# A cross attention with joined keys and masks, and a mixture of experts whose rows are gathered by one-hot lists

### Which function is being tuned?

```python
# B, S, D = 8, 256, 128; 16 heads of 64; context of 64 keys per batch
def _L3_xattn_ref(x, context, context_mask, g1, b1, g2, b2, Wq, Wkv, Wo, bo):
    xn = layer_norm(x, g1, b1)
    cn = layer_norm(context, g2, b2)
    q = xn @ Wq
    k_in, v_in = jnp.split(xn @ Wkv, 2, axis=-1)
    k_c, v_c = jnp.split(cn @ Wkv, 2, axis=-1)
    k = jnp.concatenate([k_c, k_in], axis=1)
    v = jnp.concatenate([v_c, v_in], axis=1)
    ...
    sim = jnp.einsum('bhid,bhjd->bhij', q * scale, k)
    sim = jnp.where(cm[:, None, None, :], sim, mask_value)
    sim = jnp.where(causal[None, None], mask_value, sim)
    out = jnp.einsum('bhij,bhjd->bhid', jax.nn.softmax(sim, axis=-1), v)
    ...
    return out @ Wo + bo

def _L3_ffn_ref(x, Wr, W1, W2):                 # 2048 rows, 8 experts, F = 512
    cap = max(math.ceil(t * CAPACITY_FACTOR / E), 1)          # 256
    probs = jax.nn.softmax(xf @ Wr, axis=-1)
    eidx = jnp.argmax(probs, axis=-1)
    rank = ...                                  # place among the rows of its expert
    keep = rank < cap
    xe = xf[dispatch]                           # the kept rows of each expert
    h = jnp.maximum(jnp.einsum('ecd,edf->ecf', xe, W1), 0.0)
    ye = jnp.einsum('ecf,efd->ecd', h, W2)
    ye = ye * (pe * valid.astype(ye.dtype))[:, :, None]
    y = jnp.zeros((t, d)).at[dispatch.reshape(-1)].add(ye.reshape(E * cap, d))

x = x + _L3_xattn_ref(_layernorm(x), ...)
x = x + _L3_ffn_ref(_layernorm(x), ...)
```

### What does the change do?

In the cross attention the normalised rows and the normalised context of a batch lie side by side in one tile (128 rows, 64 context keys, 128 rows), so that one matmul a head pair makes all 320 keys. The order of the keys is now first tile, context, second tile. A fence of 320 columns holds triangle, hidden keys, triangle; each query tile adds one piece of 192 columns of it instead of one triangle of 128 and one mask of 64. The exponentials go into a tile of the same layout, and the stage's first normalisation, the fence and the clearing of the context values are put in another order.

```diff
+    W = 128 + SC
...
-        self.xnT = st.sb("xnT", [128, S])
+        self.xc = st.sb("xc", [128, QT, self.W])
...
-        self.P = [st.sb(f"p{i}", [128, 2, K]) for i in range(self.PR)]
+        self.P = [st.sb(f"p{i}", [128, 2, QT, self.W]) for i in range(self.PR)]
...
+    def fenced(self, qt):
+        return slice(self.keys_of(qt) - self.W, self.keys_of(qt))
...
-            wk = w("k")[:, c * 128:c * 128 + 128]
-            pe.matmul(T.bank(k)[:, 0:SC], wk, self.cnT[:, c0, :], start=True, stop=True)
-            pe.matmul(T.bank(k)[:, SC:K], wk, xnT[:, :], start=True, stop=True).then_inc(T.full(k), 1)
+            pe.matmul(T.bank(k)[:, 0:K], w("k")[:, c * 128:c * 128 + 128],
+                      xc[:, :, :].rearrange("p t k -> p (t k)")[:, 0:K], start=True, stop=True).then_inc(T.full(k), 1)
...
-                    so = self.scores[:, j * 512:j * 512 + n]
-                    pe.matmul(so[:, n - 128:n], g["identb"][:, :], g["tri"][:, :], start=False, stop=False)
-                for j in range(2):
-                    mm = pe.matmul(self.scores[:, j * 512:j * 512 + SC], g["onesb"][:, :], g["hide"][:, c0, :],
+                    so = self.scores[:, j * 512:j * 512 + 512]
+                    mm = pe.matmul(so[:, self.fenced(qt)], g["identb"][:, :], self.fence[:, c0, self.fenced(qt)],
                                    start=False, stop=True)
...
-                    e = act.activation(self.P[m][:, hh, 0:n], self.scores[:, hh * 512:hh * 512 + n], ACT.Exp,
+                    e = act.activation(self.P[m][:, hh, :, :].rearrange("p t k -> p (t k)")[:, 0:n], self.scores[:, hh * 512:hh * 512 + n], ACT.Exp,
...
+        v.tensor_copy(self.xc[:, 0, 128:self.W], self.cnT[:, c0, :]).then_inc(self.ctx_in, 1)
...
+            for ln in lanes:
+                ln.nrm.pool(pool, 0)
             pool.wait_ge(cstep, CT + 1)
             pool.tensor_tensor(crstd[:, :], cveps[:, :], chalf[:, :], ALU.pow).then_inc(cstep, 1)
             for ln in lanes:
-                ln.nrm.pool(pool, 0)
+                ln.nrm2.pool(pool, 0)
+            for k in (0, 128 + SC):
+                pool.tensor_copy(fence[:, :, k:k + 128], g["tri"][:, :].unsqueeze(1).to_broadcast([128, B, 128]))\
+                    .then_inc(fenced, 1)
+            pool.tensor_copy(fence[:, :, 128:128 + SC], g["hide"][:, :, :]).then_inc(fenced, 1)
             for ln in lanes:
-                ln.nrm2.pool(pool, 0)
+                pool.memset(ln.vc[:, :, :], 0.0).then_inc(ln.v_set, 1)
...
```

```diff
+    xrows = nc.dram_tensor("l3f_rows", [ALL, 2 * D], F32, kind="Internal").ap()
+    done = nc.dram_tensor("l3f_done", [ALL, D], F32, kind="Internal").ap()
...
+            def weights(e):
+                sp.dma_start(w1[e][:, :], W1[e, :, :]).then_inc(w_in[e], 16)
+                sp.dma_start(w2[e][:, :, :], W2[e, :, :].rearrange("(c p) d -> p c d", p=128)).then_inc(w_in[e], 16)
+
+            sp.dma_start(xrows[:, 0:D].rearrange("(t p) d -> p t d", p=128), x[:, 0:NT, :]).then_inc(x_out, 16)
+            weights(0)
+            sp.wait_ge(xn_dve, NT // 2)
+            sp.wait_ge(xn_act, NT // 2)
+            sp.dma_start(xrows[:, D:2 * D].rearrange("(t p) d -> p t d", p=128), xn[:, :, :]).then_inc(xn_out, 16)
+            sp.dma_start(done.rearrange("(t p) d -> p t d", p=128), x[:, 0:NT, :]).then_inc(filled, 16)
+            for e in range(1, E):
+                weights(e)
+            sp.wait_ge(stored, 16 * TILES)
+            sp.wait_ge(filled, 16)
+            sp.wait_ge(y_done, TILES)
+            sp.dma_start(x[:, 0:NT, :], done.rearrange("(t p) d -> p t d", p=128)).then_inc(x_back, 16)
...
+            def gather(e):
+                for j in range(ST * e, ST * e + ST):
+                    pool.indirect_dma_start(xs[j][:, :], None, xrows, bass.IndirectOffsetOnAxis(ap=from_u[:, j:j + 1], axis=0))\
+                        .then_inc(x_in[e], 16)
+
+            def scatter(e):
+                for j in range(ST * e, ST * e + ST):
+                    pool.wait_ge(y_done, j + 1)
+                    pool.indirect_dma_start(done, bass.IndirectOffsetOnAxis(ap=to_u[:, j:j + 1], axis=0), y[j][:, :], None,
+                                            bounds_check=ALL - 1, oob_is_err=False).then_inc(stored, 16)
+
+            AHEAD = 3
+            pool.wait_ge(x_out, 16)
+            pool.wait_ge(xn_out, 16)
+            pool.wait_ge(listed, 2)
+            for e in range(AHEAD):
+                gather(e)
+            pool.wait_ge(filled, 16)
+            for e in range(E):
+                if e + AHEAD < E:
+                    gather(e + AHEAD)
+                scatter(e)
...
+            for t in range(NT):
+                pe.wait_ge(here_done, t // (NT // 2) + 1)
+                mm = pe.matmul(lps[:, 0:PARTS * TILES].rearrange("p (c j) -> p c j", c=PARTS), here[:, t, :],
+                               parted[:, :, t, :], start=(t == 0), stop=(t == NT - 1))
+            mm.then_inc(list_full, 1)
...
+            turn_rows(0)
+            for e in range(E + 1):
+                if e < E:
+                    up(e)
+                if e + 1 < E:
+                    turn_rows(e + 1)
+                if e:
...
+            v.scalar_tensor_tensor(tile_of[:, :], first[:, :], float(ST), gone[:, :], ALU.mult, ALU.add).then_inc(rt, 1)
+            v.wait_ge(rt, 14)
+            v.tensor_tensor(there[:, :, :], tile_of[:, :].unsqueeze(2).to_broadcast([128, NT, TILES]),
+                            jrow[:, :].unsqueeze(1).to_broadcast([128, NT, TILES]), ALU.is_equal).then_inc(there_done, 1)
+            for i, ts in enumerate(halves):
+                v.tensor_tensor(here[:, ts, :], row_of[:, ts].unsqueeze(2).to_broadcast([128, NT // 2, 128]),
+                                lane[:, :].unsqueeze(1).to_broadcast([128, NT // 2, 128]), ALU.is_equal).then_inc(here_done, 1)
+            v.wait_ge(there_done, 1)
+            v.wait_ge(split, 7)
+            v.tensor_tensor(parted[:, 1:PARTS, :, :], there[:, :, :].unsqueeze(1).to_broadcast([128, PARTS - 1, NT, TILES]),
+                            carried[:, :, :].unsqueeze(3).to_broadcast([128, PARTS - 1, NT, TILES]), ALU.mult)\
+                .then_inc(carried_done, 1)
...
+            v.wait_ge(list_full, 1)
+            in_row, in_tile, high, middle, low = (lps[:, c * TILES:c * TILES + TILES] for c in range(PARTS))
+            v.tensor_scalar(code[:, :], in_tile, 128.0, -128.0, ALU.mult, ALU.add).then_inc(lists, 1)
+            v.tensor_scalar(empty[:, :], in_tile, 0.0, NOWHERE, ALU.is_equal, ALU.mult).then_inc(lists, 1)
+            v.wait_ge(lists, 1)
+            v.tensor_tensor(code[:, :], code[:, :], in_row, ALU.add).then_inc(lists, 1)
+            v.wait_ge(lists, 3)
+            v.tensor_scalar(from_u[:, :], code[:, :], 0.0, None, ALU.max).then_inc(listed, 1)
+            v.tensor_tensor(to_u[:, :], code[:, :], empty[:, :], ALU.add).then_inc(listed, 1)
...
+                v.wait_ge(y_full, e + 1)
+                v.wait_ge(x_in[e], 16 * ST)
+                for t in range(ST):
+                    j = ST * e + t
+                    v.scalar_tensor_tensor(y[j][:, :], yps[e % 2][:, t * D:t * D + D], wv[:, j:j + 1], xs[j][:, 0:D],
+                                           ALU.mult, ALU.add).then_inc(y_done, 1)
```

More of the change, by code:

```diff
@@ L2769, with __init__ @@
     OUT = I0 + 4 * NP
[L2771 to L2772 removed]
+    def __init__(self, st, lane, lanes, g, w, cnT, fence):
+        self.g, self.w, self.cnT, self.fence = g, w, cnT, fence
         NP, K = self.NP, self.K
@@ L3088, in L3_xattn @@
     cnT = st.sb("cnT", [128, B, SC])
+    fence = st.sb("fence", [128, B, L3_xattn_lane.K], BF16)
     raw_in, half_set = st.sem("raw_in"), st.sem("half_set")
+    fenced = st.sem("fenced")
     cstep, cfilled, cn_done = st.sem("cstep"), st.sem("cfilled"), st.sem("cn_done")
-    lanes = [L3_xattn_lane(st, n, LANES, g, w, cnT) for n in range(LANES)]
+    lanes = [L3_xattn_lane(st, n, LANES, g, w, cnT, fence) for n in range(LANES)]
     cps = lanes[0].scores
@@ L3140, in _ @@
             v.wait_ge(loaded, 16)
+            for ln in lanes:
+                ln.nrm.take_moments(v, 0)
             v.wait_ge(raw_in, 16)
@@ L3149, in _ @@
             v.tensor_scalar(cveps[:, :], cmv[:, :, 1], EPS, None, ALU.add).then_inc(cstep, 1)
+            for ln in lanes:
+                ln.nrm.norm_rows(v, 0)
+            for ln in lanes:
+                ln.nrm2.take_moments(v, 0)
             v.wait_ge(cstep, CT + 2)
@@ L3195, in L3_ffn @@
-    prob = st.sb("prob", [128, NT])
-    hot = st.sb("hot", [128, NT, E])
+    stats, mv = st.sb("stats", [128, NT, 6]), st.sb("mv", [128, NT, 2])
+    half, veps, rstd, nb = (st.sb(n, [128, NT]) for n in ("half", "veps", "rstd", "nb"))
+    xn = st.sb("xn", [128, NT, D])
+    xnT = st.sb("xnT", [128, ALL])
+    work, cand, hot = (st.sb(n, [128, NT, E]) for n in ("work", "cand", "hot"))
     hotb = st.sb("hotb", [128, NT, E], BF16)
     below_b = st.sb("below_b", [128, 128], BF16)
-    rank = st.sb("rank", [128, NT])
```

(149 more changed lines are left out.)

261 lines of the change are left out of this document (76 added, 185 removed).

### Where does the old version spend its time?

One profiled execution on the slowest core, in us unless ns is written; L12 is line 12 of the kernel. 1 busy time (PEld: TensorE's weight loads), 2 busy tenths in 40 slices (PEclk: granted clock), 3 DMA queues, 4 the chain that ended last, 5 costly groups with the idle time before them and its releaser, 6 DMA issues. The chain is left out here.

```text
span 2530.4 us, 42115 instructions
## 1 busy us (share of the span) xinstructions
PE 1982.7 (78%) x13174; PEld 1350.3 (53%) x13174; DVE 1640.1 (65%) x4360; ACT 1062.9 (42%) x2667; POOL 943.5 (37%) x1388
## 2 busy tenths in 40 slices
PE   5996589997588538999995476767996999999732
PEld 2554358886564215656652243554664665666532
DVE  5774757776788886666659888766763446464611
ACT  2663445554334224464463433322443545445310
POOL 3550246664301105544444321213663325252422
PEclk7998689999899758999997688887998999999867
DMA  1003311111300000000000000000000000000121
GB/s 37 1 2 153 139 29 20 21 20 15 145 1 0 0 0 1 1 0 0 0 1 0 0 1 0 0 0 1 1 2 5 1 1 0 0 0 0 50 61 54
DMA packets 34066, 48.54 MB, mean 19 GB/s; under 512 B 3488, under 2 KB 29222, under 8 KB 33296
## 3 DMA queue, kind: packets, MB, share of 16 engines
q1 hardware_dynamic: 23872, 38.63, 4.4%
q0 software_dynamic: 7888, 7.22, 1.8%
q10 hardware_dynamic: 2176, 1.05, 0.1%
HBM read 37.95 MB, written 9.01 MB: 19 GB/s over the span
## 5 line engine op out<-in xcount | busy, mean ns | idle before, releaser
L2980 ACT ACTIVATE l3x_lane_p<-l3x_lane_s,l3x_lane_nmax 128x192 f32<-128x192 f32 (+1 forms) x256 | 119.0, 470 | 114.3 <-DVE l3x_lane_nmax L3037 114.3
L337 POOL TENSOR_TENSOR l2a_lane_p<-l2a_lane_p,l2a_lane_weight 128x512 f32<-128x512 f32 (+1 forms) x128 | 105.8, 827 | 110.9 <-DVE l2a_lane_weight L673 107.8
L2826 POOL TENSOR_TENSOR l3x_lane_pc<-l3x_lane_p,l3x_lane_rec 128x128 f32<-128x128 f32 x128 | 51.1, 399 | 256.7 <-DVE l3x_lane_rec L3044 255.3
L573 ACT ACTIVATE l2a_lane_p<-l2a_lane_r,l2a_lane_nmax 128x128 f32<-128x128 f32 (+1 forms) x256 | 106.1, 428 | 45.4 <-DVE l2a_lane_nmax L661 45.3
L435 PE MATMUL l2a_lane_r<-l2a_lane_kbd,l2a_lane_q 128*128 128x256 f32 (+1 forms) x256 | 109.4, 512 | 0.0
L2827 POOL TENSOR_TENSOR l3x_lane_p<-l3x_lane_p,l3x_lane_rec 128x512 f32<-128x512 f32 (+1 forms) x128 | 105.7, 826 | 0.0
L1153 DVE TENSOR_REDUCE l0a_nmax<-l0a_first 128x2 f32<-128x512 f32 x128 | 82.5, 687 | 35.0 <-PE l0a_first L943 33.1
L3037 DVE TENSOR_REDUCE l3x_lane_nmax<-l3x_lane_s 128x2 f32<-128x640 f32 (+1 forms) x128 | 87.9, 687 | 24.9 <-PE l3x_lane_s L2892 24.2
L2886 PE MATMUL l3x_lane_s<-l3x_lane_k,l3x_lane_q 64*128 64x320 f32 (+1 forms) x512 | 89.9, 428 | 8.8 <-ACT l3x_lane_p L2980 8.5
L943 PE MATMUL l0a_first<-l0a_km,l0a_q 32*128 32x512 f32 x256 | 90.5, 704 | 0.8 <-DVE l0a_nmax L1153 0.8
L393 PE MATMUL l2a_lane_r<-l2a_lane_xnT,L_attn_weights 128*128 128x256 f32 x384 | 90.5, 391 | 0.0
(11 more groups left out here) (802 smaller groups left out, 6009.7 us busy)
## 6 DMA issues: line engine op xcount, KB each, us to landing
L_ffn_weights<-L_ffn SPq DMA_DIRECT2D x1, 13435.0 KB, 36.0
l3f_w<-L_ffn_W SPq DMA_DIRECT2D x16, 256.0 KB, 4.2
L_attn_weights<-L_attn SPq DMA_DIRECT2D x1, 2449.0 KB, 11.0
L_xattn_weights<-L_xattn SPq DMA_DIRECT2D x1, 2114.0 KB, 19.7
L_ffn_weights<-L_ffn SPq DMA_DIRECT2D x16, 128.0 KB, 3.8
l0f_rows<-l0f_act SPq DMA_DIRECT2D x1, 1056.0 KB, 6.3
l0f_rowv<-L_ffn SPq DMA_DIRECT2D x1, 1024.0 KB, 4.8
l0f_acc<-sb_x SPq DMA_DIRECT2D x1, 1024.0 KB, 5.4
```

Of the source, the lines that this page charges most:

```text
L337: pool.tensor_tensor(P[:, :, 0:n], P[:, :, 0:n], by[:, i % self.PR, :].unsqueeze(2).to_broadcast([128, 2, n]), ALU.mult).then_inc(self.p_d ...
L573: e = act.activation(self.P[m][:, hh, 0:n], R.bank(k)[:, hh * S:hh * S + n], ACT.Exp, bias=self.nmax[:, m, hh:hh + 1], accum_out=self.sums ...
L2980: e = act.activation(self.P[m][:, hh, 0:n], self.scores[:, hh * 512:hh * 512 + n], ACT.Exp, bias=self.nmax[:, m, hh:hh + 1], accum_out=sel ...
```

### How long did it take before?

| what | before |
|---|---|
| median time, three runs (2532.01 to 2539.28) | 2538.42 us |
| the profiled execution's own time | 2532.22 us |
| its span | 2530.4 us |
| TensorE, VectorE, ScalarE, GpSimd busy, share of the span | 78%, 65%, 42%, 37% |
| cross attention, 2200 to 2260 us: TensorE, VectorE, ScalarE, GpSimd busy | 57.81, 36.89, 35.46, 32.90 us |
| mixture, 2417 to 2443 us: TensorE, GpSimd busy | 0.99, 15.71 us |
| mixture, 2443 to 2494 us: TensorE, GpSimd busy | 34.83, 0.00 us |
| mixture, 2494 to 2530 us: TensorE, GpSimd busy | 0.00, 15.17 us |
| a transfer of 1024 KB from x to DRAM in another stage, issue to landing | 5.4 us |

### What was predicted before the run?

The prediction took TensorE to bound the cross attention and a chain, not a full engine, to bound the mixture. Gains of 30 and 46 us gave 2538 - 30 - 46 = 2462 us, between 2436 and 2492.

### Faster or slower?

Change in run time: -2.6%.

The changed kernel takes 2472.03 us (median of four runs, 2469.62 to 2480.91) against 2538.85 us before, there too of four runs; the ratio is 0.9743, with a 95% interval of 0.9717 to 0.9768. The forecast was 2462 us, within 2436 to 2492. The profiled execution has a span of 2471.9 us.

A forecast was written before the change was run, and what follows sets the result against it.

The forecast's parts named there:

- The main cause: Mixture of experts: the 32 indirect transfers are still issued but now run beside the experts; net gain 46 us.
- The mixture's sum: Mixture, first scatter issue to last addition's end: 105 us becomes about 59, from 53 us plus 6 us for the read back.
- the balance in it: Mixture: 32 x 1.24 = 40 us of issues on GpSimd against about 39 us of experts on TensorE.
- filling the pipe and the last scatter: Mixture: added to the 40 us of issues beside the experts, these bring the estimate to 53 us.
- The routing: Ahead of the mixture's transfers: one-hot lists add some 6 us, the wider normalisation gives about as much back.
- the read of the copy: End of the mixture: 6 us for the megabyte read back into x.
- The term that failed: Cross attention: two matmuls fewer in each of 128 score steps, 49 us of modelled busy time, counted as 21 us.
- the joined keys: Cross attention: joining the keys saves 64 weight loads of 190 ns, 12 us, partly hidden, so 7 us.
- the reordered start: Start of the cross attention: the new order gives perhaps 2 us.
- The strongest way to the other side: First gather held up, issues stalled, attention steps half a microsecond longer: about 2555 us; slower by over 0.3%: 0.02.

### Why was the prediction right, and where a term was not?

**The main cause, as forecast: the indirect transfers left the critical path.** Before, the mixture of experts scattered all rows with 16 indirect transfers while TensorE stood still, ran the experts while GpSimd stood still, and gathered with 16 more. The change still issues 32, but beside the experts, and the mixture fell from 134.7 to 89.0 us. With all gathers put ahead of the experts and all scatters behind them, and nothing else changed, it took 115.7 us; with each expert a chain of its own as well, 130.3 us; with such chains but the transfers still beside them, 95.8 us. So between 26.7 us (with pipelined experts) and 34.5 us (with chains) of the mixture's 45.7 us hang on the overlap, the largest single part of a total gain of 60.2 us in the traces and 66.8 us in the medians.

**The mixture's sum held, 59 us forecast from the first indirect transfer until x is back and 59.3 us measured, and so did the balance in it.** The forecast set 40 us of issues on GpSimd against 39 us of matmuls on TensorE. GpSimd issues one transfer in about 1.3 us (1.0 us and a gap of 0.30; the forecast had 1.24), so four transfers an expert take 5.2 us; TensorE, left alone, passes an expert every 3.7 us. In the middle of the loop GpSimd sets the pace, and TensorE waits for gathers that stand behind scatters in GpSimd's order. At the ends it is the other way: GpSimd waits 5.62 us for the first results and 2.58 and 1.24 us for the last ones, which the forecast's 13 us for filling the pipe and the last scatter covered. With the second product of an expert put back directly behind its first, an expert took 4.69 us, still under 5.2, and the mixture 87.8 us: the new order on TensorE, which looks like a clear gain in the code, is worth nothing while the transfers run beside it. An expert had taken 6.5 us before, at that same order on TensorE. Of these 1.8 us, 1.2 go with the copies that no longer wait on ScalarE for an earlier expert's result: with that wait put back an expert took 5.85 us.

**The routing and the read of the copy held too.** The routing got 0.3 us longer (28.95 against 28.64 us), where the forecast let six more microseconds of lists be paid back by the wider normalisation. The megabyte read back into x landed 6.3 us after its issue, for 6 us in the forecast.

**The term that failed: two small matmuls fewer in each attention step were put down at 21 us, from a row that says 193 ns each; they gave 3.0 us.** The cross attention gained 14.5 us instead of the 30 that the forecast added up from 21 for these matmuls, 7 for the joined keys and 2 for the reordered start. The timeline gives each of the three. These weight loads open the second of the four rounds, its loop of score steps (the load with the context) and its output product, before:

```profile
2061.80 0.26 PEld L2841 LDWEIGHTS l3x_lane_t<-sb_ident,l3x_lane_again_xn 128*128 128x128 f32 x2
...
2086.87 0.19 PEld L2872 LDWEIGHTS l3x_lane_t<-L_xattn_weights,l3x_lane_ctx 128*128 128x128 f32 x1 [0.24 <-issue]
...
2162.89 0.41 PEld L2924 LDWEIGHTS l3x_lane_t<-L_xattn_weights,l3x_lane_ot 128*128 128x128 f32 x3 [0.17 <-issue]
```

and after:

```profile
2057.04 0.36 PEld L2846 LDWEIGHTS l3x_lane_t<-sb_ident,l3x_lane_again_xn 128*128 128x128 f32 x3
...
2080.25 0.19 PEld L2877 LDWEIGHTS l3x_lane_t<-L_xattn_weights,l3x_lane_ctx 128*128 128x128 f32 x1 [0.24 <-issue]
...
2155.52 0.52 PEld L2927 LDWEIGHTS l3x_lane_t<-L_xattn_weights,l3x_lane_ot 128*128 128x128 f32 x4 [0.17 <-issue]
```

| part of the cross attention | before | after | gain over the stage | forecast |
|---|---|---|---|---|
| from the load of the context to the first transposes | 15.1 us | 11.3 us | 3.8 us | 2 us |
| projections of a round, with the joined keys (first round; the others) | 27.6; 25.1 us | 25.9; 23.2 us | 7.3 us | 7 us |
| loop of 32 score steps, in each of four rounds | 76.0 us | 75.3 us | 3.0 us | 21 us |
| from the last output product to the mixture | 10.39 us | 9.94 us | 0.45 us | not named |

So 256 matmuls fewer are worth 12 ns each. The joined keys gave what was forecast, but in part by luck: the forecast took 7 us out of 64 weight loads, 12 us, where the trace shows 128 of them, 24 us.

The stage was bounded by TensorE as the forecast said: in the loop it was busy for 10.00 of 10 us before. What was wrong is the price. A row's mean is the time from a matmul's start to its modelled end, and in this stream the next one starts long before that. The timeline of the kernel before says so, if read for the distance from one weight load to the next rather than for lengths. The triangle's two loads, the mask's two, and the load that follows:

```profile
2014.21 0.11 PEld L2890 LDWEIGHTS l3x_lane_s<-sb_tri,sb_identb 128*128 128x128 bf16 x2 [0.23 <-issue]
...
2014.28 0.15 PEld L2892 LDWEIGHTS l3x_lane_s<-sb_hide,sb_onesb 128*128 128x128 bf16 x2
...
2014.36 0.30 PEld L2937 LDWEIGHTS l3x_lane_t<-l3x_lane_ptc,l3x_lane_vc 128*128 128x128 f32 x2
```

and the same place after the change:

```profile
2009.88 0.11 PEld L2895 LDWEIGHTS l3x_lane_s<-l3x_fence,sb_identb 128*128 128x128 bf16 x2 [0.22 <-issue]
...
2009.98 0.30 PEld L2940 LDWEIGHTS l3x_lane_t<-l3x_lane_ptc,l3x_lane_vc 128*128 128x128 f32 x2
```

Four matmuls held the stream for 0.15 us, two wider ones hold it for 0.10 us, 0.05 us less; of that the loop got 0.024 us a step shorter. The columns are the same, and there was little else to save: with 1024 more such matmuls of 64 columns in the changed kernel the loops took 22.3 us more, 21.8 ns for a whole matmul with its columns, while their row still said 194 ns. At that price even 256 whole matmuls are 5.6 us, not 21.

On this the Trainium skill, "TensorE: Matmul & The Clock Gate", section "Back-to-back issue gap", gives about 60 cycles, an issue floor of about 25 ns, for matmuls of up to 64 columns, taken by themselves; by that, as an estimate, 1024 of them would cost about 26 us. The 27.5 ns between the weight loads of the added matmuls and the 21.8 ns by the loops' length lie on either side of it, although each of these matmuls has a weight load of its own, which that figure leaves out.

**The strongest way to the other side did not come.** The forecast named two things that could make the kernel slower: strided operands in the attention, half a microsecond a step, and transfers that hold up the first gather. The strided exponentials and products cost nothing that shows (the exponentials' mean is 473 ns after, 470 before; GpSimd's larger product 827 ns after and 826 before), and the first gather comes 0.3 us later in its stage than the first scatter did before.

**What stays open.** Of the mixture's gain 4.4 us come back neither with the transfers apart nor with the experts as chains, and no run splits them. The medians differ by 6.6 us more than the two stages in the traces; the spans of the two profiled executions differ by 58.5 us. The cross attention, behind the same unchanged stages, began between 1933.6 and 1948.2 us in the profiled executions of these kernels, so single executions scatter by more than that; no stage can be named for it.

### What carries over to other kernels?

When two engines take turns, price a change by the longer of the two once they run side by side, and then ask which of them sets the pace: a reordering on the other is worth nothing until that one is faster. In a full stream, do not price a small matmul by its row's mean. The distance between the starts of its neighbours comes nearer, and was still too high here (27.5 against 21.8 ns for a matmul added, 0.05 against 0.024 us a step for the merge). If a merge keeps the columns, expect it to save little. To price something too small to time, add many of it to the engine that is full and divide, but take the length of the loop that they stand in and not of the whole stage.

### What did the runs show of the hardware?

A bfloat16 matmul of 64 columns with its weight load, 1024 of them added to a full TensorE at a granted clock of 1.00, made its loops 21.8 ns longer each, against 193 to 194 ns in its row. GpSimd needs about 1.25 to 1.30 us for each indirect transfer of 128 rows that it issues, for gathers of 1 KB rows and scatters of 512 B rows alike, and beside the experts it kept nearly the pace that it has alone (about 1.0 us and 0.30 us of gap, against 0.94 to 0.98 and 0.30 us). The first expert's first product after the routing, with the clock granted at 0.50 (its lower level, 1.2 GHz) in the 6 us before, took 3.78 us against 1.89 us for later ones, and this held for the run with the transfers apart, where TensorE had been idle for 23.53 us. Within the experts an idle time of 3.16 us was followed by a stretch of 5.5 us with a granted clock of 0.69 on the mean, in which two products took 2.87 and 2.67 us against 1.95 and 1.89 us later.
